# A transformer block on one core: 110 matmuls on a matrix of ones ahead of the first transposes

**Profiler page.** The page is one execution under the profiler, slowest core; times in us unless marked ns, Lnnn a source line. Parts: engine busy times, 40 slices in busy tenths (PEclk is TensorE's granted clock), DMA queues, the critical chain, the costliest instruction groups (busy, mean ns, idle before and its releaser), DMA issues.

```text
span 737.0 us, 17329 instructions
## 1 busy us (share of the span) xinstructions
PE 684.5 (93%) x5450; PEld 420.6 (57%) x5451; DVE 568.9 (77%) x1772; ACT 424.2 (58%) x877; POOL 313.5 (43%) x447
## 2 busy tenths in 40 slices
PE   3888999999999999999999999989899999999970
PEld 2654343343444444444444444445799999999970
DVE  5967899899999989899988999951466666666635
ACT  3465676776777777877777776756223333333320
POOL 2161544625335745554664565541233333333330
PEclk9798899999999999999999999989999999999995
DMA  8780535537554543374333435401522222223219
GB/s 199 171 202 2 103 113 117 152 86 145 164 114 135 139 119 116 100 177 132 113 118 93 136 88 136 149 19 30 116 38 48 50 50 48 52 47 54 47 34 342
DMA packets 115108, 79.12 MB, mean 107 GB/s; under 512 B 59697, under 2 KB 99121, under 8 KB 114913
## 3 DMA queue, kind: packets, MB, share of 16 engines
q1 hardware_dynamic: 108368, 65.00, 36.2%
q0 software_dynamic: 4608, 9.71, 4.2%
q10 hardware_dynamic: 2064, 3.58, 1.7%
HBM read 45.00 MB, written 32.84 MB: 106 GB/s over the span
## 4 chain that ended last, share of the span: by engine, by line
PE 76%; DMA 6%; DVE 6%; POOL 4%; ACT 3%; SPq 3%; issue 3%; POOLq 0%; DVEq 0%; ACTq 0%
PE ps L1403 16%; PE ps L1492 16%; PE ps L1356 16%; PE ps L1385 14%; PE ps L1502 8%; DVE junk L1131 2%; DVE mx L1136 2%; POOL prob_sb L716 2%; PE ps L1415 2%; PE ps L1296 2%; DMA xn_all<-routed 2%; DMA qs<-mt 1%; DMA bo_row<-in_L_attn_bo 1%; ACT prob_sb L862 1%; PE ps L1281 1%
## 5 line engine op out<-in xcount | busy, mean ns | idle before, releaser
L862 ACT ACTIVATE prob_sb<-ps 128x512 f32<-128x512 f32 (+1 forms) x608 | 306.6, 576 | 122.6 <-PE ps L1385 96.8
L1131 DVE CUSTOM_DVE_ANT_0 junk<-ps,causal_sb 128x256 bf16<-128x256 f32 (+3 forms) x512 | 220.0, 486 | 33.8 <-PE ps L1356 31.5
L1356 PE MATMUL ps<-ks,qs 75*128 75x512 bf16 (+3 forms) x768 | 226.8, 332 | 3.1 <-ACT vall L802 2.0
L1385 PE MATMUL ps<-qs,ks 103*128 103x128 bf16 (+4 forms) x1152 | 227.2, 277 | 1.8 <-DMA qs<-mt 1.2
L716 POOL TENSOR_SCALAR_AFFINE_SELECT prob_sb<-prob_sb 128x512 f32<-128x512 f32 x128 | 83.9, 668 | 190.6 <-ACT prob_sb L862 190.0
L1136 DVE TENSOR_REDUCE mx<-ps 128x1 f32<-128x512 f32 x256 | 158.0, 680 | 7.8 <-PE ps L1356 5.3
L1403 PE MATMUL ps<-prob_sb,vs 128*32 128x512 f32 (+3 forms) x1536 | 159.3, 502 | 1.8 <-POOL prob_sb L716 1.7
L1356 PEld LDWEIGHTS ps<-ks,qs 75*128 75x128 bf16 x768 | 70.5, 98 | 132.7 <-DVE mx L1136 49.0
L1492 PE MATMUL ps<-row_out_all,qs 128*128 128x128 f32 x1136 | 138.6, 275 | 4.1 <-DVE qs L1161 4.1
L1385 PEld LDWEIGHTS ps<-qs,ks 78*128 78x128 bf16 (+1 forms) x1152 | 102.9, 99 | 64.5 <-ACT prob_sb L862 9.2
L1492 PEld LDWEIGHTS ps<-row_out_all,qs 128*128 128x128 f32 x1136 | 132.5, 192 | 4.7 <-DVE qs L1161 4.4
(11 more groups left out here) (142 smaller groups left out, 416.4 us busy)
## 6 DMA issues: line engine op xcount, KB each, us to landing
qs<-q_split SPq DMA_DIRECT2D x96, 96.0 KB
ks<-k_split SPq DMA_DIRECT2D x96, 96.0 KB
results<-ot SPq DMA_DIRECT2D x32, 256.0 KB, 2.3
slots<-padrow SPq DMA_DIRECT2D x9, 520.0 KB, 7.7
row_x<-slots SPq DMA_DIRECT2D x144, 32.0 KB
q_split<-attn SPq DMA_DIRECT2D x10, 256.0 KB, 4.3
attn<-results SPq DMA_DIRECT2D x4, 512.0 KB, 5.3
weights<-in_L_ffn_Wg SPq DMA_DIRECT2D x8, 256.0 KB
```

The lines of the kernel that those rows point to most:

```text
L862: nc.scalar.activation(prob[u % PROBS][:, h:h + heads, 0:n], ps[:, score_bank(g, j), 0:heads * n].rearrange("p (c t) -> p c t", c=heads), ...
L1131: ins = nc.vector.tensor_tensor_reduce(out=junk[bank][:, k * n:(k + 1) * n], in0=src, in1=causal_sb[:, HALF - n:HALF], scale=1.0, scalar=N ...
L1356: last = nc.tensor.matmul(ps[:, bank_of("chunk", g, i), k * n:(k + 1) * n], qs[g % 2][0:ROW_MAX, qt // QT, h + k, (qt % QT) * P:(qt % QT + ...
L1385: last = nc.tensor.matmul(ps[:, score_bank(g, j), k * n + lo - q0:k * n + hi - q0], ks[g % 2][0:rows, kt // QT, h + k, (kt % QT) * P:(kt % ...
```

**Timings so far.**

| | before |
|---|---|
| runs, us | 743.85, 750.59, 739.79; median 743.85 |
| profiled execution, us | 738.76 |
| its span, us | 737.0 |
| mean granted TensorE clock | 0.964 |
| TensorE matmul busy | 684.5 us (93%) |
| VectorE busy | 568.9 us (77%) |
| ScalarE busy | 424.2 us (58%) |
| GpSimd busy | 313.5 us (43%) |

**Computes.**

```python
# x: 4 x 1024 x 128
xn = _layernorm(x, axis=-1)
x = x + attn(xn, Wq, bq, Wk, bk, Wv, bv, Wo, bo) + ffn(xn, Wr, Wg, Wu, Wd)

# attn
q, k, v = (proj(Wq, bq), proj(Wk, bk), proj(Wv, bv))      # 16 heads of 8
attn = jnp.einsum('bhqd,bhkd->bhqk', q, k) * scale
alibi = -slopes[:, None, None] * (t - 1 - jnp.arange(t, dtype=x.dtype))[None, None, :]
attn = jnp.where(causal, attn + alibi, jnp.finfo(x.dtype).min)
p = jax.nn.softmax(attn, axis=-1)
out = jnp.einsum('bhqk,bhkd->bhqd', p, v).transpose(0, 2, 1, 3).reshape(b, t, c)
return out @ Wo + bo

# ffn
logits = flat_x @ Wr                                      # 8 experts
top_vals, top_idx = jax.lax.top_k(logits, TOP_K)          # 2 chosen
rw = jax.nn.softmax(top_vals)
h = jax.nn.silu(g) * u                                    # hidden 512
eo = jnp.einsum('neh,ehc->nec', h, Wd) * DEPTH_SCALE
out = jnp.einsum('ne,nec->nc', combine, eo)
```

**Change tried.** VectorE sets `ones_bf` as its very first instruction, in place of GpSimd, and counts it on a new semaphore. TensorE waits for that and multiplies the 128x128 bf16 matrix with itself 110 times, into PSUM bank 7, before it waits for the identity and the first normalised tokens. Nothing reads these results. The two waits on `s_ones` are lowered by one.

```diff
+FIRST_MATMULS = 110
...
-        s_silu = sem("s_silu")
+        s_silu, s_begin = sem("s_silu"), sem("s_begin")
...
 # GpSimd
-            nc.gpsimd.memset(ones_bf[:, :], 1.0).then_inc(s_ones, 1)
             for i in range(2):
                 nc.gpsimd.memset(vs[i][:, :, :, :], 0.0).then_inc(s_ones, 1)
-            pool.wait_ge(s_ones, 3)
+            pool.wait_ge(s_ones, 2)
...
 # VectorE
+            nc.vector.memset(ones_bf[:, :], 1.0).then_inc(s_begin, 1)
             measure(0)
...
 # TensorE
+            pe.wait_ge(s_begin, 1)
+            for _ in range(FIRST_MATMULS):
+                nc.tensor.matmul(ps[:, 7, 0:P], ones_bf[:, :], ones_bf[:, :], start=True, stop=True)
             pe.wait_ge(s_ident, 16)
             for i in range(2):
                 transpose_tokens(0, i)
...
-            pe.wait_ge(s_ones, 5)
+            pe.wait_ge(s_ones, 4)
```

**Outcome.** The edit saved 0.6% of the run time.

| | before | after |
|---|---|---|
| median of 20 runs, us | 743.51 (737.83 to 750.59) | 740.31 (731.87 to 748.95) |
| ratio to before, 95% interval | | 0.994 (0.9915 to 0.9965) |
| profiled execution, us | 738.76 | 738.57 |
| its span, us | 737.0 | 736.7 |
| its mean granted clock | 0.964 | 0.967 |

The change makes the kernel about 0.6% faster: small, and within 2%, but its interval lies clear of 1. Runs of the same kernel differ by 17 us, and the granted clock goes with them: of the 20 runs after, the fastest (731.87 us) had a mean clock of 0.972 and the slowest (748.95 us) one of 0.949.

What follows compares the result with a forecast made beforehand. The prediction took the routing's wait for the last constant load, landing at 20.58 us, as the bound. Of 3.4 us gained on TensorE about none pass it, so the sum is about 0 us: 743.0 us, between 737.5 and 748.5 us.

Steps and rivals of the forecast that it cites:

- The warm start: TensorE before the tokens: 110 added matmuls end near 10.8 us; transposes lose about 0.9 us, projections shrink from 6.0 to 3.6 us.
- the gappy work before (7.7 us): TensorE's first work in the kernel before: starts at half speed, reaches full speed some 7.7 us after its first instruction.
- the wait for the last constant: Before the routing: the load lands at 20.58 us whatever TensorE does; of 3.4 us gained, about none pass.
- The step that failed: Behind the wait: the clock falls to 0.50 within 2 us as the routing's 8-column matmuls run; the change does not prevent it.
- The named way to a slower time: Before the routing: longer idle time drops the clock, routing and what follows run at half speed a few us longer; 747 us.
- The size of the gain: Whole kernel: about 0 us, perhaps 1 us gained; chance 0.94 of a time within 2%.
- The term that was mis-sized: VectorE and ScalarE finish the first splits earlier: perhaps 1 us gained.

**Why the prediction was right on the whole, and where it was not.**

**The warm start comes, and fits.** The forecast was that the added matmuls end near 10.8 us, about when the tokens arrive, and that transposes and projections then run at full speed. They ended at 9.54 us, with the tokens used from 10.67 us on; the transposes took 1.06 us instead of 1.94 us, and one projection 1.10 us instead of 2.05 us. They start at 1.14 us and not at 0.6 us, and TensorE reached full speed sooner than I took from the gappy work before (7.7 us): in the trace the starts of the single matmuls lie 0.107 us apart for the first 4.4 us and 0.056 us apart from there. That time is not fixed: in the other four traces with the same 110 matmuls it was 2.6, 4.0, 5.1 and 5.9 us, and they ended between 8.71 and 10.25 us, ahead of the tokens each time.

**The gain is stopped by the wait for the last constant; this is the main cause of the small outcome, with a second limit behind it.** The forecast was that of 3.4 us gained on TensorE about nothing passes the wait for the output bias. TensorE was done 3.2 us sooner, at 16.2 us, and stood idle 3.27 us where it had stood 1.24 us; the bias landed at 19.45 us. Then more was taken back: the routing took 3.58 us against 2.82 us, since the idle stretch had brought the clock to 0.50. With 60 more matmuls in the idle stretch, and nothing else changed, the routing took 1.95 us and the values 2.03 us instead of 3.50 us, at a granted clock of 1.00, and six runs had a median of 736.82 us, ratio 0.9892 (0.9826 to 0.9958). At the first score chunk, the kernel before stood at 40.23 us and the kernel after at 40.63 us: nothing of the warm start was left. But the kernel after with its routing freed from this wait, and nothing else changed, was no faster (743.07 us), so the wait is the first stop and not the only one.

**The step that failed was the cause of the low clock behind the wait.** I wrote that the clock falls as the routing's 8-column matmuls run. They alone do not bring it down: with the added matmuls left out, in an execution where no idle time came before the routing, the routing took 1.85 us and the values 2.03 us, and with the idle stretch filled 1.95 and 2.03 us. Idle times of 3.27 and 4.51 us were followed by routings of 3.58 and 3.55 us. Shorter ones of 1.03 and 1.27 us were followed by 1.95 us, but the clock fell some 7 us later, within the second batch's routing (2.26 and 2.63 us), and before the change 1.24 us were followed by a fall within the first routing. What decides between these stays open. The named way to a slower time, the longer idle stretch that drops the clock, did happen; it cost 0.76 us on the routing and not the 4 us that I gave it.

**A second limit, which I had not seen, decides what an earlier start is worth.** I took the wait for the bias as the only thing in the way. With the routing freed from it, the second batch began on TensorE at 21.89 us instead of 26.27 us, and yet the kernel took 743.07 us, ratio 1.0033. What the traces show behind it is a collision of VectorE with GpSimd. VectorE normalises the last two batches in sixteen operations of 0.34 us, from about 32 us on. GpSimd's splits of the second batch, which cut its float32 queries and keys into bf16 parts, start when ScalarE has copied its queries, thus sooner with a faster TensorE, and while one of them runs (2.1 us) one operation of VectorE takes up to 2.3 us. By the traces, one execution of each kernel:

| kernel | GpSimd begins, us | the sixteen operations, us | first products, us | span of this execution, us |
|---|---|---|---|---|
| before | 36.78 | 6.17 | 75.95 | 737.0 |
| after | 36.62 | 4.19 | 75.18 | 736.7 |
| after, added matmuls left out | 33.80 | 13.82 | 83.45 | 744.7 |
| after, routing freed from the bias | 34.07 | 9.36 | 75.79 | 735.4 |
| before, routing freed from the bias | 33.88 | 13.83 | 81.58 | 744.7 |
| before, GpSimd held until VectorE is done | 37.05 | 4.19 | 72.59 | 729.6 |
| after, GpSimd held until VectorE is done | 37.59 | 4.19 | 78.36 | 735.7 |
| after, idle stretch filled | 32.01 | 13.83 | 81.35 | 740.8 |
| the same, GpSimd held until VectorE is done | 35.19 | 4.19 | 73.52 | 731.2 |

The last two lines differ by the one wait of GpSimd, and the first products with the values came at 81.35 us and at 73.52 us. The third line shows that the collision does not need the change: there the bias landed at 19.1 us, TensorE did not idle, GpSimd began early, and the execution was among the longest. The collision is not all, either: with GpSimd held, the kernel after still began its products at 78.36 us, in an execution whose clock was 0.50 from 42 to 50 us. From the first products to the end all nine took 657 to 663 us. The Trainium skill says of this (SBUF — State Buffer, "SBUF: two separate sides") that VectorE and GpSimd share one pair of ports, that a VectorE instruction in a two-port performance mode, or with two inputs in SBUF beside a GpSimd instruction that reads SBUF, contends for it, and that whoever starts first holds it for the whole instruction while the other blocks. No run here shows which mode these instructions had. The traces agree that it is a block and not a share: one VectorE operation passes for each GpSimd operation, in 2.1 to 2.3 us beside a TENSOR_TENSOR of 2.1 us and in 1.17 us beside a CAST of 1.04 us. They do not bear out the order: in the kernel before the last of the sixteen starts at 36.68 us, 0.10 us ahead of GpSimd's split, and it is the one that takes 2.32 us, while the split takes its usual 2.13 us.

**The size of the gain was put too low.** I had about 0 us, perhaps 1 us; measured were 0.6% (0.35 to 0.85%), that is 3 to 6 us, with 740.31 us against 743.0 us forecast, inside the range. The term that was mis-sized is the one on VectorE and ScalarE, which I called perhaps 1 us. VectorE normalised the second batch from 19.68 us on instead of 21.45 us and began the sixteen operations of the last two at 32.05 us instead of 32.83 us, which took them out of GpSimd's way. With that collision taken away by a wait, the kernel before reached a ratio of 0.9964 (0.991 to 1.0018), and the kernel after 0.9946 (0.9904 to 0.9988), no better than without it. That points to a lessened collision as a part of the 0.6%; the intervals do not settle it, and the cause of the gain stays open. That 740.31 us fell into the forecast range owes something to its width, 11 us. That the added matmuls and not the moved memset bring the gain rests on as little: without them the ratio was 0.9975 (0.9934 to 1.0017).

**What to carry to other kernels.**

Before TensorE is warmed up ahead of its first work, look for the next wait that does not depend on TensorE: the time won in front of it turns into idle time, and idle time can bring the clock down again, so the stretch up to the wait has to be filled too (1.95 us instead of 3.58 us for the next stage here). Then ask which engine an earlier result sets off, and what runs beside it: here it set off GpSimd on top of VectorE, and one more wait on GpSimd took the sixteen operations from 13.83 us to 4.19 us. Where the runs of one kernel scatter by 2%, judge such a change by the start times of the stages over several traces, and the time only by many runs: here the start of the first products varied by 11 us between traces, and what followed by only 6 us.

**What the runs showed of the hardware that had not been expected.**

A GpSimd TENSOR_TENSOR of 128x1024 float32 (2.1 us) beside VectorE's 128x128 float32 TENSOR_SCALAR with scalars from SBUF takes the latter from 0.34 us to as much as 2.3 us, with GpSimd's own operation hardly slower (at most 2.19 us against 2.12 us).

The same 110 back-to-back matmuls, started at 1.14 us in every trace, ran 0.107 us apart for the first 2.6 to 5.9 us and 0.056 us apart from there; the moment of the rise differed by over 3 us from one execution to the next.

The granted clock in the records is not to be trusted ahead of its first fall. In the kernel before it reads 1.00 from 10 to 20 us, while the first projection took 2.05 us there and the same work later in the stage 1.02 us. The durations show the half speed, the clock row does not, and the mean clock of the kernel before counts this stretch as full speed.
